# Attention with routed experts on one core: two head groups projected at once into a ring slot, keys taken out by ScalarE

### What does this kernel compute?

```python
def reference(x, ...):
    c_q, c_kv = x @ W_DQ, x @ W_DKV                 # latent width 32 each
    Q = concat([heads(c_q @ W_UQ), rope(heads(c_q @ W_QR))])     # 8 + 4 per head
    K = concat([heads(c_kv @ W_UK), rope(x @ W_KR)])             # rotary part shared by all heads
    V = heads(c_kv @ W_UV)
    scores = clip(Q @ K.T, -80, 80), causal mask
    attn = softmax(scores / sqrt(12)) @ V @ W_O
    x = layernorm(x + attn)
    e = argmax(x @ gate_w.T + gate_b + expert_bias)              # one expert per token
    x = layernorm(x + relu(x @ w1[e] + b1[e]) @ w2[e] + b2[e])
```

### Which lines change?

A projection now makes two head groups (a pair). Its two matmuls take different halves of the rows of `latent` and `w_kq` (keys of both groups from rows 0 to 63, queries of both from rows 64 to 127) and write the two banks of one ring slot, not `misc`. ScalarE copies the keys out, VectorE multiplies the queries; GpSimd casts each to its upper part. The projection stands before the weighting of its step. The job table has other steps. At the start the first head group's rows are sent alone and ScalarE makes its upper parts. Some small tiles of the expert stage now lie in `prob[0]` and `b2` in `rope_q`.

```diff
 P_SLOTS = 5
 LAG = 3
-OWN_JOBS = {0: ("project", 2, 0), 2: ("project", 3, 0), 6: ("project", 2, 1), 8: ("project", 3, 1),
-            9: ("turn", 0, 0), 22: ("turn", 0, 1), 26: ("turn", 1, 0), 28: ("flip", 0), 29: ("out", 0),
+LAST_IN_PROB_0 = (B * UB - 1) // P_SLOTS * P_SLOTS + 1
+OWN_JOBS = {3: ("project", 1, 0), 8: ("project", 1, 1),
+            16: ("turn", 0, 0), 23: ("turn", 0, 1), 26: ("turn", 1, 0), 28: ("flip", 0), 29: ("out", 0),
             33: ("turnx", 0), 34: ("gate", 0), 35: ("rank", 0)}
-LATE_JOBS = {4: ("turn", 1, 1), 5: ("flip", 1), 7: ("out", 1), 11: ("turnx", 1), 12: ("gate", 1), 13: ("rank", 1)}
-NEXT_JOBS = {10: ("latent", 0), 14: ("latent", 1), 15: ("v", 0), 16: ("v", 1), 18: ("project", 0, 0),
-             20: ("project", 1, 0), 23: ("project", 0, 1), 25: ("project", 1, 1)}
-FIRST_JOBS = [("latent", 0), ("project", 0, 0), ("project", 1, 0), ("latent", 1), ("v", 0), ("project", 0, 1)]
-FIRST_STEP_JOBS = {1: ("project", 1, 1), 3: ("v", 1), 5: ("project", 2, 0), 7: ("project", 3, 0),
-                   11: ("project", 2, 1), 12: ("project", 3, 1)}
+LATE_JOBS = {4: ("turn", 1, 1), 6: ("flip", 1), 7: ("out", 1), 10: ("turnx", 1), 12: ("gate", 1), 14: ("rank", 1)}
+NEXT_JOBS = {18: ("latent", 0), 20: ("latent", 1), 24: ("v", 0), 25: ("project", 0, 0), 30: ("v", 1), 31: ("project", 0, 1)}
+FIRST_JOBS = [("latent", 0), ("project", 0, 0), ("latent", 1), ("v", 0), ("project", 0, 1)]
+FIRST_STEP_JOBS = {1: ("v", 1), 3: ("project", 1, 0), 8: ("project", 1, 1)}
...
+def fills():
+    out = [numbered(job, 0) for job in FIRST_JOBS if job[0] == "project"]
+    for u in range(B * UB):
+        out += [("score", u, 0), ("score", u, 1)] + ([step_job(u, "project")] if step_job(u, "project") else [])
+    return out
+FILLS = fills()
+FILL_NO = {fill: i for i, fill in enumerate(FILLS)}
...
         w_latent = sb("w_latent", [D, P])
-        w_kq = sb("w_kq", [P, NHG, P])
+        w_kq = sb("w_kq", [P, PAIRS, P])
         w_v = sb("w_v", [LATENT, HEADS * DH])
         w_o = sb("w_o", [HEADS * DH, D])
         xT = sb("xT", [D, S])
         latent = sb("latent", [P, S])
-        whole_kq = [sb(f"whole_kq{i}", [P, QC]) for i in range(2)]
-        parts = [sb(f"parts{i}", [P, 2, QC], F32R) for i in range(2)]
+        whole_k = [sb(f"whole_k{i}", [P, QC]) for i in range(2)]
+        whole_q = [sb(f"whole_q{i}", [P, QC]) for i in range(2)]
+        key_parts = [sb(f"key_parts{i}", [P, 2, QC], F32R) for i in range(2)]
+        query_parts = [sb(f"query_parts{i}", [P, 2, QC], F32R) for i in range(2)]
         keys = [sb(f"keys{i}", [P, S], F32R) for i in range(NHG)]
...
-        def slot(u, half):
-            return ring[(2 * u + half) % RING_SLOTS]
+        def slot(fill):
+            return ring[FILL_NO[fill] % RING_SLOTS]
...
+        def parts_spread(eng, i):
+            if i >= 2:
+                b, pair, c = PROJECTS[i - 2]
+                for hg in (2 * pair, 2 * pair + 1):
+                    eng.wait_ge(kq_in[hg][c], (b + 1) * 64)
...
-            def spread(b, hg, c):
-                sp.wait_ge(lower_part, PROJECT_NO[b, hg, c] + 1)
+            def spread(b, pair, c):
+                sp.wait_ge(lower_keys, PROJECT_NO[b, pair, c] + 1)
                 if b:
-                    sp.wait_ge(scored, 2 * ((b - 1) * UB + (hg // 2 + 1) * NU))
-                spread_keys(sp, b, hg, c)
-                spread_queries(sp, b, hg, c)
+                    sp.wait_ge(scored, 2 * ((b - 1) * UB + (pair + 1) * NU))
+                for hg in (2 * pair, 2 * pair + 1):
+                    spread_keys(sp, b, hg, c)
+                sp.wait_ge(lower_queries, PROJECT_NO[b, pair, c] + 1)
+                for hg in (2 * pair, 2 * pair + 1):
+                    spread_queries(sp, b, hg, c)
...
-            sp.wait_ge(lower_part, 1)
+            sp.wait_ge(lower_keys, 1)
             spread_keys(sp, 0, 0, 0)
+            sp.wait_ge(lower_queries, 1)
+            sp.wait_ge(kq_in[0][0], 64)
+            spread_keys(sp, 0, 1, 0)
+            spread_queries(sp, 0, 1, 0)
+            spread(0, 0, 1)
+            load_xT(1)
             spread(0, 1, 0)
-            spread(0, 0, 1)
-            spread(0, 1, 1)
-            load_xT(1)
-            spread(0, 2, 0)
-            spread(0, 3, 0)
...
-            def upper_of(b, hg, c):
-                i = PROJECT_NO[b, hg, c]
-                pool.wait_ge(proj_out, i + 1)
-                if i >= 2:
-                    b0, hg0, c0 = PROJECTS[i - 2]
-                    pool.wait_ge(kq_in[hg0][c0], (b0 + 1) * 64)
-                pool.tensor_copy(parts[i % 2][:, 0, :], whole_kq[i % 2][:]).then_inc(upper_part, 1)
+            def upper_of(b, pair, c):
+                i = PROJECT_NO[b, pair, c]
+                pool.wait_ge(keys_out, i + 1)
+                parts_spread(pool, i)
+                pool.tensor_copy(key_parts[i % 2][:, 0, :], whole_k[i % 2][:]).then_inc(upper_keys, 1)
+                pool.wait_ge(queries_out, i + 1)
+                pool.tensor_copy(query_parts[i % 2][:, 0, :], whole_q[i % 2][:]).then_inc(upper_queries, 1)
...
-            def turn_queries(b, hg, c):
-                i = PROJECT_NO[b, hg, c]
+            def turn_queries(b, pair, c):
+                i = PROJECT_NO[b, pair, c]
                 dve.wait_ge(projected, i + 1)
                 if i >= 2:
-                    dve.wait_ge(lower_part, i - 1)
-                dve.tensor_tensor(whole_kq[i % 2][:], misc[:], rope_q[:, c * QC:(c + 1) * QC], ALU.mult
-                                  ).then_inc(proj_out, 1)
-            def lower(b, hg, c):
-                i = PROJECT_NO[b, hg, c]
-                dve.wait_ge(upper_part, i + 1)
-                dve.tensor_tensor(parts[i % 2][:, 1, :], whole_kq[i % 2][:], parts[i % 2][:, 0, :], ALU.subtract
-                                  ).then_inc(lower_part, 1)
+                    dve.wait_ge(lower_queries, i - 1)
+                dve.tensor_tensor(whole_q[i % 2][:], slot(("project", b, pair, c))[:, QC:2 * QC],
+                                  rope_q[:, c * QC:(c + 1) * QC], ALU.mult).then_inc(queries_out, 1)
+            def lower_of_keys(b, pair, c):
+                i = PROJECT_NO[b, pair, c]
+                dve.wait_ge(upper_keys, i + 1)
+                dve.tensor_tensor(key_parts[i % 2][:, 1, :], whole_k[i % 2][:],
+                                  key_parts[i % 2][:, 0, :], ALU.subtract).then_inc(lower_keys, 1)
+            def lower_of_queries(b, pair, c):
+                i = PROJECT_NO[b, pair, c]
+                dve.wait_ge(upper_queries, i + 1)
+                dve.tensor_tensor(query_parts[i % 2][:, 1, :], whole_q[i % 2][:], query_parts[i % 2][:, 0, :],
+                                  ALU.subtract).then_inc(lower_queries, 1)
...
+            dve.wait_ge(weighted, LAST_IN_PROB_0)
...
+            def keys_evac(b, pair, c):
+                i = PROJECT_NO[b, pair, c]
+                act.wait_ge(projected, i + 1)
+                if i >= 2:
+                    act.wait_ge(lower_keys, i - 1)
+                act.activation(whole_k[i % 2][:], slot(("project", b, pair, c))[:, 0:QC], ACT.Copy).then_inc(keys_out, 1)
...
+                if first_job[0] == "project":
+                    keys_evac(0, *first_job[1:])
                 if first_job == FIRST_JOBS[1]:
-                    act.wait_ge(lower_part, 1)
-                    spread_queries(act, 0, *first_job[1:])
+                    act.wait_ge(keys_out, 1)
+                    act.activation(key_parts[0][:, 0, :], whole_k[0][:], ACT.Copy).then_inc(upper_keys, 1)
+                    act.wait_ge(queries_out, 1)
+                    act.activation(query_parts[0][:, 0, :], whole_q[0][:], ACT.Copy).then_inc(upper_queries, 1)
+                    act.wait_ge(lower_queries, 1)
+                    spread_queries(act, 0, 0, 0)
...
+                if step_job(u, "project"):
+                    keys_evac(*step_job(u, "project")[1:])
+                elif job_at(u // UB, u % UB):
                     kind, *which = job_at(u // UB, u % UB)
                     job(kind, which[0])
...
-            def project(b, hg, c):
-                claim_misc(("project", b, hg, c))
+            def claim_ring(fill):
+                n = FILL_NO[fill] - RING_SLOTS
+                if n >= 0 and FILLS[n][0] == "score":
+                    _, u, half = FILLS[n]
+                    pe.wait_ge(exped, 2 * u + half + 1)
+                elif n >= 0:
+                    pe.wait_ge(queries_out, PROJECT_NO[FILLS[n][1:]] + 1)
+                    pe.wait_ge(keys_out, PROJECT_NO[FILLS[n][1:]] + 1)
+            def project(b, pair, c):
+                fill = ("project", b, pair, c)
+                claim_ring(fill)
                 pe.wait_ge(latent_out, NQC * b + c + 1)
-                pe.matmul(misc[:], w_kq[:, hg, :], latent[:, c * QC:(c + 1) * QC], start=True, stop=True
-                          ).then_inc(projected, 1)
+                for i in range(2):
+                    r = slice(i * Q0, (i + 1) * Q0)
```

(101 more changed lines are left out.)

### What did one profiled run look like?

How to read it: one execution, slowest core, us unless ns; L and a number is a source line. 1 busy time by engine, 2 the same in 40 slices (tenths; PEclk the granted TensorE clock), 3 DMA queues, 4 the chain that set the end, 5 groups by cost and what they waited for, 6 DMA issues and landing times. The chain is left out here.

```text
span 466.6 us, 12398 instructions
## 1 busy us (share of the span) xinstructions
PE 430.2 (92%) x4259; PEld 233.6 (50%) x4259; DVE 370.6 (79%) x838; ACT 348.1 (75%) x548; POOL 166.9 (36%) x165
## 2 busy tenths in 40 slices
PE   7899999999999999999999999997999899699980
PEld 5543443434344344344443443443444798599970
DVE  4598789989896988989799889999888388366670
ACT  0697887988779888887988988787987554466650
POOL 8112112106315211431512115322002566688882
PEclk9999999999999999999999999998999899899995
DMA  3746647845442570156118305443410356577710
GB/s 100 193 124 147 156 122 152 205 128 126 102 94 68 131 162 6 42 119 138 46 35 187 77 1 136 91 99 89 115 25 1 93 145 165 156 185 212 196 55 6
DMA packets 33181, 51.67 MB, mean 111 GB/s; under 512 B 5675, under 2 KB 16337, under 8 KB 33120
## 3 DMA queue, kind: packets, MB, share of 16 engines
q1 hardware_dynamic: 25504, 37.04, 34.0%
q10 hardware_dynamic: 5344, 9.57, 7.3%
q0 software_dynamic: 2272, 4.27, 2.7%
HBM read 20.82 MB, written 5.33 MB: 56 GB/s over the span
## 5 line engine op out<-in xcount | busy, mean ns | idle before, releaser
L950 ACT ACTIVATE prob<-ring 128x1024 f32<-128x1024 f32 x288 | 273.9, 1036 | 44.9 <-PE ring L1096 43.7
L1114 PE MATMUL o_acc<-prob,v_stat 128*32 128x512 f32 (+3 forms) x1536 | 154.5, 497 | 3.2 <-DVE prob L626 2.5
L1096 PE MATMUL ring<-queries,keys 32*128 32x512 f32 (+3 forms) x1536 | 122.5, 382 | 0.9 <-ACT prob L950 0.9
L1096 PEld LDWEIGHTS ring<-queries,keys 32*128 32x128 f32 x1536 | 66.5, 184 | 72.8 <-issue 43.2
L519 POOL CAST parts<-whole_kq 128x512 fp32r<-128x512 f32 x32 | 39.1, 1221 | 139.0 <-DVE whole_kq L594 139.0
L626 DVE SCALAR_TENSOR_TENSOR prob<-prob,mask_hi 128x1024 f32<-128x1024 f32 (+1 forms) x80 | 86.1, 1076 | 0.0
L612 DVE TENSOR_SCALAR prob<-prob 128x2048 f32<-128x2048 f32 x64 | 77.4, 1220 | 7.2 <-ACT prob L950 6.2
L1023 ACT ACTIVATE prob<-ring,b1T 128x128 f32<-128x128 f32 x156 | 44.5, 368 | 38.0 <-PE ring L1214 16.8
L625 DVE TENSOR_SCALAR prob<-prob 128x1024 f32<-128x1024 f32 (+1 forms) x80 | 63.4, 793 | 11.8 <-ACT prob L950 11.6
L527 POOL DMA_INDIRECT by_expert<-xrow,index x32 | 42.9, 1341 | 50.9 <-DVE index L721 43.1
L1114 PEld LDWEIGHTS o_acc<-prob,v_stat 128*32 128x32 f32 x1536 | 34.1, 109 | 51.2 <-issue 34.0
(11 more groups left out here) (106 smaller groups left out, 312.7 us busy)
## 6 DMA issues: line engine op xcount, KB each, us to landing
queries<-parts SPq DMA_DIRECT2D x62, 256.0 KB, 3.9
v_stat<-in_w ACTq DMA_DIRECT2D x34, 256.0 KB
keys<-parts SPq DMA_DIRECT2D x64, 128.0 KB, 2.4
queries<-by_expert SPq DMA_DIRECT2D x39, 66.0 KB
xrow<-in_x_rows SPq DMA_DIRECT2D x8, 264.0 KB, 4.2
xT<-in_x_T SPq DMA_DIRECT2D x8, 256.0 KB
v_stat<-in_w SPq DMA_DIRECT2D x5, 256.0 KB
out<-prob,queries POOLq DMA_INDIRECT x39
```

The source lines that it names most:

```text
L950: act.activation(prob[u % P_SLOTS][:, 2 * half:2 * half + 2, :].rearrange("p h s -> p (h s)"), slot(u, half)[:], ACT.Exp, scale=SCALE).the ...
L1096: last = pe.matmul(out[:, j % 2 * QC + off:j % 2 * QC + off + w], keys[hg][r, kt * P:(kt + 1) * P], queries[hg][r, qc, part, QC - w:QC], s ...
L1114: last = pe.matmul(o_acc[j * VW:(j + 1) * VW, QC - w:QC], v_stat[b % 2][:, hg, kt, j, :], prob[u % P_SLOTS][:, j, off:off + w], start=begi ...
```

### How long did it take before?

| | |
|---|---|
| median of 3 runs | 463.29 us (462.84 to 463.92) |
| profiled execution | 468.31 us, span 466.6 us |
| TensorE matmul busy | 430.2 us (92%) |
| TensorE weight load busy | 233.6 us (50%) |
| VectorE busy | 370.6 us (79%) |
| ScalarE busy | 348.1 us (75%) |
| GpSimd busy | 166.9 us (36%) |
| granted TensorE clock, mean | 0.978 of full |
| DMA | 51.67 MB, mean 111 GB/s |

### What did the forecast say?

The prediction took attention to be bound by ScalarE's exponentials in steps with no job and by TensorE in projection steps. It summed 463.3 - 13 + 6 - 1 = about 455.3 us, range 448.5 to 464.

### Faster or slower?

New time over old: 0.9733, so faster.

The changed kernel takes 450.58 us (median of 4 runs, 450.2 to 455.0) against 463.61 us before (here a median of 4 runs, measured beside it); the ratio is 0.9733, with a 95% interval from 0.9667 to 0.9798. Measured again beside the fifth experiment it took 450.34 us against 464.58 us, 0.9669 (0.9633 to 0.9706). So the change takes 13 to 14 us away. The profiled execution after took 455.0 us (span 453.3 us), that of before 468.31 us; both are longer than the timed ones.

What follows compares the result with a forecast made beforehand.

Steps and rivals of the forecast that it cites:

- the main mechanism: Attention projection steps on TensorE: a pair's two 64-row matmuls overlap, costing about the 1.12 us of one projection.
- a gain at the start: Before the first scores: one projection, about 2 us, leaves the chain, but transfers are still needed; 1 us gained.
- the rival: Projection pairs on TensorE: half-height matmuls run one after the other, 18 us more, giving 473 us; slower given 0.15.
- The term of 13 us for the removed steps: Attention stage: some 16 steps lose their projection and fall from 2.73 to 1.92 us, 13 us less.
- the 6 us given back: Remaining projection steps: key copy and ring-slot wait make each 3.1 us, not 2.73; 16 times 0.37 lost.

Runs made afterwards that it cites:

- the fifth experiment: Changed kernel repeated (450.34 us), beside the changed kernel without the wait that sends the first head group's rows alone: 451.53 us, 0.9707 of before.

### Why was the prediction right, and where its terms were not?

The forecast was 455.3 us, faster, with 448.5 to 464 as its range; 450.6 us lies in it. The direction and the main mechanism hold. That the forecast came as near as 5 us is in part luck: it gave back 6 us that were not lost, left out 5.7 us that were gained elsewhere, and counted a gain at the start where some 4 us were lost.

**The main cause: a pair of projections costs TensorE what one did.** In a step with a projection TensorE, not ScalarE, sets the pace: 2.73 us against 1.8 us in a step without a job. The change makes 16 projections instead of 32, and 14 steps instead of 29 have one; the others lie ahead of the first step. A pair's two matmuls on 64 rows each take 1.13 us together and start 0.01 us apart; with the same work as two matmuls on all 128 rows, one behind the other, they took 1.98 us, the step grew from 2.73 to 3.59 us, and the kernel took 462.55 us against 450.3 to 450.6. This also answers the rival, that the halves run one after the other. The Trainium skill, TensorEngine Tiling (Array Packing), section Key Properties, says that different tiles of the array can load weights and multiply in parallel, and its section Gotcha 1: PSUM Pressure says that different row tiles write to different PSUM banks. The two halves do write to the two banks of one slot, and the trace agrees, 1.13 against 1.98 us.

**The term of 13 us for the removed steps was about right, by errors that partly cancel.** The prediction took 16 steps, each 2.73 - 1.92 = 0.81 us shorter. Against the kernel that has the new job table but still single projections, the changed one is 6.5 us shorter over the second and third sequence, in which it has 8 fewer projection steps: 0.81 us each. But 1.92 us is half of four exponentials with the end of the last; eight of them, in the kernel before, show that two more steps add only 7.44 - 3.83 = 3.61 us, or 1.8 us a step:

```profile
134.92 3.83 ACT L950 ACTIVATE prob<-ring 128x1024 f32<-128x1024 f32 x4 [0.72 <-PE ring L1096]
...
346.28 7.44 ACT L950 ACTIVATE prob<-ring 128x1024 f32<-128x1024 f32 x8 [0.83 <-PE ring L1096]
```

So a removed projection saves more: the steps with a projection and those with no job are together 7.9 us shorter over these two sequences, 1.0 us for each of the 8. Of this, 1.3 us are lost in the steps that turn the normalized rows (2.63 us on average, not 2.30), where TensorE waits for VectorE. The count was wrong as well: 15 steps lose their projection, not 16, and the sixteenth was counted a second time as the gain at the start.

**The step that failed is the 6 us given back.** The forecast put a remaining projection step at 3.1 us, for a wait for a ring slot and for ScalarE's copy of the keys. It measured 2.73 us in the typical step, and 2.55 to 2.88 us in the four kinds of the second and third sequence. The copy of 0.60 us lies in the idle 0.79 us that ScalarE had anyway: with the copy moved to VectorE that step was still 2.73 us, and the kernel took 453.8 us. The slot was free, or nearly so (a wait of 0.18 us in four of the steps). With the projection placed behind the weighting, the kernel took 453.8 us: ahead of it, the projection fills a gap of 0.76 us while `o_acc` is emptied. So this term was about 0.

**A term was missing: the other jobs' new steps.** The kernel before with nothing but the new table took 458.99 us, 5.7 us less than before (3 to 7 us by the interval). In the old table the flip of the attention stood one step behind the turn whose result it needs, and TensorE waited 0.67 us for VectorE in three steps; these 2.0 us are gone, and with them 1.4 us of waits for the same result ahead of projections and 2.1 of the 2.5 us for the normalized rows. TensorE waits 2.3 us more for `o_acc` in exchange. The prediction read the diff's table only for the number of projections. In the changed kernel the waits for the normalized rows are back at 2.0 us.

**The start went the other way.** The forecast gave it 1 us of gain. The first exponential came 0.4 us later, and step 8 began 4 us later (39.2 against 35.3 us), although two projections fewer lie ahead of it. It came behind the transfers of the second head group and a stretch of 10.2 us at half the clock. Sending both groups together took the wait of 2.7 us away, but gave 451.5 us against 450.3, no gain. What lowers the clock there wasn't isolated.

Together: 10.6 us for the 13 steps from step 8 on that lose a projection, 5.8 us for the job table (both from the traces) and 4 us lost up to step 8 make 12 us. The timed runs differ by 13 to 14 us; the rest is not located.

### What carries over to other kernels?

Two products whose contraction is at most 64 rows can be put on different halves of the array and in different banks: here the pair took 1.13 us where one product had taken 1.12, and as TensorE paced the step, each step that no longer needs a projection became 0.8 to 1.0 us shorter. Work moved to an engine that waits in just that step can be free, as the key copy of 0.60 us was; check the idle time of that step, not the engine's share of the span. When a diff moves jobs in a static schedule, read each pair of neighbours: a job one step behind the one that feeds it can make the pacing engine wait, here 0.67 us each time, and the new table as a whole was worth 5.7 us.

### What did the runs show that was not expected?

The granted TensorE clock over 18 to 40 us was 0.77 in the changed kernel's profile, and in all five other profiles with the new start; it was 1.00 before and in the kernel that has nothing but the new table. It is one stretch of 10.2 us at the lower level of 1.2 GHz. In the repeat of the changed kernel it reached from 20.8 to 31.0 us, and without the wait that sends the first head group alone from 19.0 to 29.2 us (stretch, length, busy us of PE, PEld, DVE, ACT, POOL, then the granted clock, DMA share, GB/s):

```profile
20.80:31.00 10.20, 7.45 (x44) 2.91 (x44) 6.84 (x9) 6.32 (x11) 1.44 (x2) 0.50 0.93 232
```

```profile
19.00:29.20 10.20, 9.35 (x60) 4.81 (x60) 7.31 (x9) 8.12 (x13) 1.44 (x2) 0.50 0.75 190
```

So TensorE stayed at the lower level while it was busy for 7.45 us, and also while it was busy for 9.35 us, of the 10.2. Ahead of the stretch it had run short warming matmuls and idled 1.4 us (2.3 us without the wait) before the first scores; before the change there was no such idle time. Whether that is the cause no run tells. At the lower level a pair of projections took 2.08 us instead of 1.13 (repeat of the changed kernel):

```profile
26.78 2.08 PE L1144 MATMUL ring<-latent,w_kq 64*128 64x512 f32 x4
```

Two matmuls on all 128 rows cost less than twice one: 1.98 us for two in a row against 1.12 us for a single one. A matmul leaves two records of 0.59 to 0.70 us here, and each starts 0.43 to 0.53 us behind the one before it, so the second matmul adds 0.86 us.
